# Phase 2 of a four-phase transformer kernel: routing weights spread by DMA from DRAM, gated values kept in PSUM, weight turning and experts in one block

## The diff under test

The second phase is rewritten as `glu_phase`, one block in place of two: the transposes of its weights (`turnW`) stand in the same instruction streams as the first chunk's normalisation and routing. The routing weights, transposed, are stored to a DRAM buffer by a DMA and spread over the partitions by one or more DMAs for each of 14 tiles, into a ring of 7 SBUF tiles; the selector matmuls, their PSUM bank and ScalarE's copies are gone. GpSimd multiplies Silu's result instead of the product; VectorE multiplies in place in PSUM, and the rounding and the subtraction read PSUM. The second up ring has three banks. On VectorE the subtraction of a unit now stands ahead of the next unit's multiplication. The steps of the ranking and the statistics are dealt out one to a unit.

```diff
-            act1 = sb(st, "act1" + tag, [P, 2, CW]) if glu else None
-            HH, HL = (sb(st, n + tag, [P, HD, CW], f32r) for n in ("HH", "HL"))
-            WB = sb(st, "WB" + tag, [P, 2, CW])
-            U1 = Ring(bank[0:2] if glu else bank[0:4], sem(st, "u1_full" + tag), sem(st, "u1_free" + tag))
-            U2 = Ring(bank[2:4], sem(st, "u2_full" + tag), sem(st, "u2_free" + tag))
-            EO = Ring(bank[4:6], None, sem(st, "eo_free" + tag))
-            R = Ring(bank[6:7], sem(st, "r_full" + tag), sem(st, "r_free" + tag), sem(st, "r_high" + tag))
-            WBK = Ring(bank[7:8], sem(st, "wb_full" + tag), sem(st, "wb_free" + tag))
+            FINISH = {5: "back", 6: "add", 7: "stats", 8: "scales"}
+            AHEAD = {0: "norm", 9: "normT", 11: "weights", 12: "logits", 13: "compare", 14: "ties", 15: "ranks",
+                     16: "weigh", 17: "weightsT"}
+            act1 = sb(st, "act1", [P, HD, CW])
+            WB, acc = sb(st, "WB2", [P, SLOTS, CW]), sb(st, "acc2", [P, CW])
+            U1 = Ring(bank[0:2], sem(st, "u1_full"), sem(st, "u1_free"))
+            U2 = Ring(bank[2:5], sem(st, "u2_full"), sem(st, "u2_free"))
+            EO, s_eo = (bank[5], bank[7]), sem(st, "eo_free")
+            R = Ring(bank[6:7], sem(st, "r_full2"), sem(st, "r_free2"), sem(st, "r_high2"))
+            K = Ring(bank[0:6], sem(st, "turn_full"), sem(st, "turn_free"), sem(st, "turn_high"))
+            s_wb = [sem(st, f"wb_landed{k}") for k in range(SLOTS)]
+            wmem, s_stored = nc.dram_tensor("wmem", [2, 1 + ER, CW], fp32, kind="Internal"), sem(st, "weights_stored")
...
                 for v in range(NU):
                     do("up", v, c, q)
-                        if user[s][0] - 1 == v:
-                            do("spread", s, c, q)
-                        if user[s][0] - 1 == v - NU and not last:
-                            do("spread", s, c + 1, 1 - q)
-                    past("hidden", v - TURN)
-                    past("down", v - LAG)
+                    past_unit("split", v - 1)
+                    past_unit("gate", v)
+                    past_unit("down", v - LAG)
...
+                    if v in FINISH and not first:
+                        do(FINISH[v], r_item(c, 0), c - 1, 1 - q)
+                    if v in AHEAD and not last:
+                        do(AHEAD[v], r_item(c, ITEM.get(AHEAD[v], 0)), c + 1, 1 - q)
...
             def run(eng, do, clear=lambda: None):
+                turns = lambda a, b: [do("turnW", n, 0, 0) for n in range(a, min(b, len(items)))]
                 do("norm", 0, 0, 0)
+                turns(0, 5)
                 do("normT", 0, 0, 0)
+                turns(5, 7)
+                do("weights", 1, 0, 0)
+                turns(7, 10)
+                do("logits", 1, 0, 0)
+                for stage in ("compare", "ties", "ranks", "weigh"):
+                    do(stage, 0, 0, 0)
+                do("weightsT", 2, 0, 0)
+                turns(10, len(items))
+                steps(0, 0, True, False, do)
...
             with nc.Block() as block:
+                @block.sync
+                def _(sp):
+                    load(sp)
+                    def spread(c, q):
+                        sp.wait_ge(gates.s_wt, c + 1)
+                        sp.dma_start(wmem[q, :, :], gates.WT[q][:, :]).then_inc(s_begun, 16)
+                        sp.wait_ge(s_begun, 16 * (c + 1))
+                        sp.sem_inc(s_stored, 1)
+                        for s in range(NS):
+                            if s >= SLOTS:
+                                sp.wait_ge(s_gated, gated(c, user[s - SLOTS][-1]))
+                            elif not (isinstance(c, int) and c == 0):
+                                sp.wait_ge(s_gated, gated(c - 1, user[s + SLOTS][-1]))
+                            for e, at, n in pieces[s]:
+                                sp.dma_start(WB[at:at + n, s % SLOTS, :],
+                                             wmem[q, e:e + 1, :].to_broadcast([n, CW])).then_inc(s_wb[s % SLOTS], 16)
+                    spread(0, 0)
+                    with sp.Fori(0, CHUNKS // 2 - 1) as i:
+                        spread(i * 2 + 1, 1)
+                        spread(i * 2 + 2, 0)
+                    spread(CHUNKS - 1, 1)
...
                         elif stage == "down":
-                            pe.wait_ge(s_lo, n + 1)
+                            U2.wait_read(pe, n)
-                        elif stage == "spread":
-                            gates.ready(pe, R, v, c)
-                            WBK.wait_free(pe, c * NS + v)
-                            w, x_ = gates.product(v)
-                            pe.matmul(WBK.bank(0)[:, :], w, x_, start=True, stop=True).then_inc(WBK.full, 1)
...
+                            pe.matmul(to, W3H[0:m, v, :], HH[0:m, v % HD, :], start=v == 0, stop=False)
+                            pe.matmul(to, W3L[0:m, v, :], HH[0:m, v % HD, :], start=False, stop=False)
+                            pe.matmul(to, W3H[0:m, v, :], HL[0:m, v % HD, :], start=False, stop=v == NU - 1).then_inc(s_down, 1)
...
                     def do(stage, v, c, q):
                         n = c * NU + v
                         if stage == "up":
                             m = rows(v)
-                                U2.wait_free(act, n)
-                                U1.wait_full(act, n)
-                                act.activation(act1[0:m, v % 2, :], U1.bank(v)[0:m, :], ACT.Silu).then_inc(U1.free, 1)
-                        elif stage == "hidden":
+                            past(s_hid, act, n + 1 - HD)
+                            U1.wait_full(act, n)
+                            act.activation(act1[0:m, v % HD, :], U1.bank(v)[0:m, :], ACT.Silu).then_inc(U1.free, 1)
+                        elif stage == "split":
                             m = rows(v)
-                            wait_count(act, s_down, n + 1 - HD)
-                            if weighted[v] is None:
-                                U2.wait_read(act, n)
-                            else:
-                                act.wait_ge(s_gated, gated(c, v))
-                            act.copy(HH[0:m, v % HD, :], hid[0:m, v % HD, :]).then_inc(s_hi, 1)
...
+                        if stage == "up" and v in source:
+                            m, s = rows(v), source[v]
+                            U1.wait_read(pool, c * NU + v)
+                            pool.wait_ge(s_wb[s % SLOTS], landed(c, s))
+                            pool.tensor_tensor(act1[0:m, v % HD, :], act1[0:m, v % HD, :], WB[0:m, s % SLOTS, :],
                                                ALU.mult).then_inc(s_gated, 1)
...
                         n = c * NU + v
-                        if stage == "up" and glu:
+                        if stage == "gate":
                             m = rows(v)
-                            wait_count(dve, s_lo, n + 1 - HD)
-                            U1.wait_read(dve, n)
+                            if v in source:
+                                dve.wait_ge(s_gated, gated(c, v))
+                            else:
+                                U1.wait_read(dve, n)
                             U2.wait_full(dve, n)
-                            dve.tensor_tensor(hid[0:m, v % HD, :], U2.bank(v)[0:m, :], act1[0:m, v % 2, :],
-                                              ALU.mult).then_inc(U2.free, 1)
-                        elif stage == "hidden":
+                            to = U2.bank(v)[0:m, :]
+                            dve.tensor_tensor(to, to, act1[0:m, v % HD, :], ALU.mult).then_inc(s_hid, 1)
+                        elif stage == "split":
                             m = rows(v)
-                            wait_count(dve, s_down, n + 1 - HD)
                             dve.wait_ge(s_hi, n + 1)
-                            dve.tensor_tensor(HL[0:m, v % HD, :], hid[0:m, v % HD, :], raw(HH[0:m, v % HD, :]),
-                                              ALU.subtract).then_inc(s_lo, 1)
...
```

More of the change, by code:

```diff
@@ new lines, in glu_phase @@
+        def glu_phase(st, items, rows, W1H, W1L, W2H, W2L, W3H, W3L, gates, load):
+            NU, NS, SLOTS, HD, LAG = NU0, ER + RU, 7, 3, 3
+            user = [[MAIN + MAIN * s + k for k in range(MAIN)] if s < ER else [E0 * MAIN + s - ER] for s in range(NS)]
+            source = {u: s for s in range(NS) for u in user[s]}
+            pieces = [[(1 + s, 0, P)] if s < ER else [(e, at, n) for e, _, n, at in REST_PIECES[s - ER]] for s in range(NS)]
+            NG = len(source)
+            FINISH = {5: "back", 6: "add", 7: "stats", 8: "scales"}
+            AHEAD = {0: "norm", 9: "normT", 11: "weights", 12: "logits", 13: "compare", 14: "ties", 15: "ranks",
+                     16: "weigh", 17: "weightsT"}
+            ITEM = {"normT": 1, "weights": 2, "logits": 2, "weightsT": 3}
+            XH, XL = ([sb(st, f"{n}2{q}", [P, CW], f32r) for q in range(2)] for n in ("XH", "XL"))
```

(142 more changed lines are left out.)

263 lines of the change are left out of this document (75 added, 188 removed).

## What the kernel has to compute

```python
def _swiglu(u, w1, w2, w3):
    h = jnp.einsum('...d,hd->...h', u, w1)
    v = jnp.einsum('...d,hd->...h', u, w2)
    return jnp.einsum('...h,dh->...d', jax.nn.sigmoid(h) * h * v, w3)
...
x = x + _L0_xattn_ref(_layernorm(x, axis=-1), ctx_512, ...)      # phase 1
# phase 2: _L0_ffn_ref(_layernorm(x), ...)
gate = jnp.einsum('bsd,ed->bse', x, Wg) + routing_bias           # E = 8, D = 128
_, top_idx = jax.lax.top_k(gate, K)                              # K = 4
mask = jax.nn.one_hot(top_idx, E, dtype=gate.dtype).sum(-2)
masked_gate = jnp.where(mask > 0, gate, -jnp.inf)
weights = jax.nn.softmax(masked_gate, axis=-1) * mask
out = _swiglu(x, Ws1, Ws2, Ws3)                                  # shared expert, H = 341
h1 = jnp.einsum('bsd,ehd->ebsh', x, W1)
h2 = jnp.einsum('bsd,ehd->ebsh', x, W2)
eo = jnp.einsum('ebsh,edh->ebsd', jax.nn.sigmoid(h1) * h1 * h2, W3)
out = out + jnp.einsum('ebsd,bse->bsd', eo, weights)
```

## Where the time went without the edit

| what | value |
|---|---|
| time, median of 3 runs | 1245.18 us (1245.12 to 1245.33) |
| profiled execution: own time, span | 1243.0 us, 1241.3 us |
| busy over the span: PE, DVE, ACT, POOL | 88%, 74%, 51%, 53% |
| 500 to 600 us: PE, DVE, ACT, POOL busy | 92.48, 73.87, 61.29, 55.85 us |
| granted TensorE clock, 500 to 600 us | 1.00 |
| DMA rate, 500 to 600 us | 1 GB/s |
| DMA rate, 370 to 400 us | 97 GB/s |
| load of names `nat<-in_itok_BxS2xS`, 896 KB | 14.9 us from issue to landing |

### Its profile

How to read it: one execution, slowest core, us unless ns; L and a number is a source line. 1 busy time by engine, 2 the same in 40 slices (tenths; PEclk the granted TensorE clock), 3 DMA queues, 4 the chain that set the end, 5 groups by cost and what they waited for, 6 DMA issues and landing times. The chain is left out here.

```text
span 1241.3 us, 21458 instructions
## 1 busy us (share of the span) xinstructions
PE 1089.0 (88%) x6397; PEld 833.1 (67%) x6399; DVE 912.5 (74%) x1833; ACT 632.8 (51%) x1151; POOL 653.8 (53%) x558
## 2 busy tenths in 40 slices
PE   4899999999985999999999999999749999993675
PEld 3677777777775777777767777778528888882332
DVE  4667676766665687777677677776648999995996
ACT  2344334434433565656666666666425555552665
POOL 4442144224304556565555555656338999886451
PEclk8899999999997999999999999999869999997555
DMA  5600000000003000000000000000090000000001
GB/s 135 166 17 18 7 13 15 7 15 14 6 1 93 1 1 1 1 1 2 1 0 0 1 1 0 0 1 1 18 118 1 1 0 1 0 0 1 17 17 34
DMA packets 55859, 22.60 MB, mean 18 GB/s; under 512 B 36204, under 2 KB 54894, under 8 KB 55790
## 3 DMA queue, kind: packets, MB, share of 16 engines
q1 hardware_dynamic: 54526, 20.98, 8.0%
q10 hardware_dynamic: 1264, 0.85, 0.3%
HBM read 19.73 MB, written 2.10 MB: 18 GB/s over the span
## 5 line engine op out<-in xcount | busy, mean ns | idle before, releaser
L974 POOL TENSOR_TENSOR hid<-hid,WB 128x512 f32<-128x512 f32 (+1 forms) x176 | 255.8, 1465 | 207.3 <-DVE hid L995 193.3
L1001 DVE TENSOR_TENSOR HL<-hid,HH 128x512 fp32r<-128x512 f32 x192 | 175.6, 915 | 99.9 <-ACT HH L947 97.6
L947 ACT CAST HH<-hid 128x512 fp32r<-128x512 f32 x192 | 119.6, 623 | 102.4 <-POOL hid L974 96.6
L636 POOL TENSOR_TENSOR QB<-QH,one 128x512 bf16<-128x512 f32 x64 | 64.9, 1041 | 189.2 <-ACT QH L594 189.0
L995 DVE TENSOR_TENSOR hid<-bank,act 128x512 f32<-128x512 f32 x192 | 131.0, 683 | 18.2 <-ACT act L935 11.1
L935 ACT ACTIVATE act<-bank 128x512 f32<-128x512 f32 x192 | 115.0, 599 | 33.7 <-PE bank L889 27.6
L1472 ACT ACTIVATE HH<-bank 128x512 fp32r<-128x512 f32 x128 | 76.8, 600 | 82.5 <-PE bank L1433 81.6
L889 PE MATMUL bank<-XH,W2H 128*128 128x512 f32 x192 | 77.6, 404 | 18.3 <-DVE hid L995 18.3
L1225 POOL TENSOR_TENSOR masked<-same,chl 128x512 fp32r<-128x512 f32 x64 | 84.0, 1314 | 17.0 <-DVE same L1216 17.0
L954 ACT COPY WB<-bank 128x512 f32<-128x512 f32 x112 | 65.5, 585 | 47.2 <-POOL hid L974 37.0
L1514 DVE SCALAR_TENSOR_TENSOR HL<-bank,HH 128x512 fp32r<-128x512 f32 x128 | 83.6, 681 | 3.7 <-ACT HH L1472 3.4
(11 more groups left out here) (257 smaller groups left out, 2811.4 us busy)
## 6 DMA issues: line engine op xcount, KB each, us to landing
X<-in_x SPq DMA_DIRECT2D x4, 512.0 KB, 9.7
st_t<-in_ctx SPq DMA_DIRECT2D x16, 128.0 KB, 2.8
st_v<-in_ctx SPq DMA_DIRECT2D x64, 32.0 KB, 2.2
nat<-in_L_ffn_W SPq DMA_DIRECT2D x4, 512.0 KB
out<-X SPq DMA_DIRECT2D x8, 256.0 KB, 2.3
cn<-in_ctx SPq DMA_DIRECT2D x2, 896.0 KB, 12.9
nat<-in_itok_BxS2xS SPq DMA_DIRECT2D x2, 896.0 KB, 14.9
nat<-in_L_ffn_W SPq DMA_DIRECT2D x1, 1024.0 KB
```

What stands on the lines that cost most here:

```text
L947: act.copy(HH[0:m, v % HD, :], hid[0:m, v % HD, :]).then_inc(s_hi, 1)
L974: pool.tensor_tensor(hid[0:m, v % HD, :], hid[0:m, v % HD, :], WB[0:m, s % 2, :], ALU.mult).then_inc(s_gated, 1)
L1001: dve.tensor_tensor(HL[0:m, v % HD, :], hid[0:m, v % HD, :], raw(HH[0:m, v % HD, :]), ALU.subtract).then_inc(s_lo, 1)
```

## On the chip

Faster: a run takes 3.9% less time than it did.

The changed kernel took 1196.76 us (median of 4 runs, 1196.07 to 1197.33), the kernel before 1245.26 us in the same comparison: the ratio is 0.9607 (95% interval 0.9591 to 0.9624), 48.5 us faster. The profiled execution has a span of 1194.9 us.

The account below looks back on a forecast made before the run. The prediction took TensorE to bound phase 2, with the VectorE and ScalarE loop just at its pace. Eight chunks save 38 us and the start perhaps 5 us: 1245 - 43 = 1202 us, 1172 to 1232 us in 8 cases of 10.

Parts of the forecast that it names:

- TensorE is the engine that sets the phase, and 14 matmuls fewer are 3.3 us a chunk: Phase 2: TensorE is nearest to full; taking the 14 spread matmuls off it removes 3.3 us a chunk.
- A chunk falls from 60.0 to about 55.3 us, eight save 38 us: Phase 2: TensorE's floor of about 53 us plus 2 us of side steps gives about 55.3 us a chunk, saving 38 us.
- The sum of 1202 us: Whole kernel: 1245 us less 43 us, from 38 us over eight chunks and perhaps 5 us at the start.
- The loop of VectorE and ScalarE stands at 2.15 us beside TensorE: Phase 2, each unit: multiply, round and subtract take 1.99 us, with handovers perhaps 2.15 us, just TensorE's own pace.
- 2 us a chunk for ranking and statistics that don't fit: Phase 2, VectorE: ranking and statistics fit partly into its hole in the loop; 2 us a chunk allowed for the rest.
- One block saves 5 us at the start: Start of phase 2: transposes and first routing in one block save perhaps 5 us, part lost to queued weight stores.
- The DMA as the way to a slower end: Spreading DMA: 3.67 MB a chunk at 60 GB/s takes 61 us, ending near 1260 us; held unlikely, any slower end 0.15.
- The gain that the prediction put down to shorter waits: Phase 2, TensorE: some 3.5 us a chunk of waits before, such as 1.52 us for VectorE; second ring gets a third bank.

## Afterwards

### Why the prediction held, and which of its terms were off

The largest single cause of the 48.5 us is that the routing weights are no longer spread by TensorE: with the selector matmuls and ScalarE's copies alone taken out of the kernel before (a tile of ones for the weights) it took 1217.57 us, 28.4 us less, 22.9 us of it between the starts of the phase's first and last unit. The second, nearly as large but reached by elimination, is the new gating: the weight goes onto Silu's result and the product stays in PSUM, with a third bank, some 27 us. Dealing the ranking out over the units, with TensorE's transposition of the weights right behind it, gives 12.9 us of it back.

- **TensorE is the engine that sets the phase, and 14 matmuls fewer are 3.3 us a chunk: right.** After the change units start 2.10 us apart, nine matmuls of 0.233 us; 14 matmuls a chunk put back cost 20.7 us, where 26 us was the full price; the phase by itself grew by 22.7 us, because the wait at unit 17 took up the rest, and its first product came 2.0 us earlier in that execution.
- **A chunk falls from 60.0 to about 55.3 us, eight save 38 us: right in size, in part because errors offset each other.** It is 55.13 us: 50.4 us of matmuls where 51.1 us were summed, 2.8 us of transposes and small products where 2 us were estimated, and 2.0 us of waits. From the first to the last unit the phase is 44.9 us shorter, the first chunk being shorter still (52.57 us). The sum of 1202 us lay 5 us above the 1196.76 us measured; what follows the last unit's start is 3.6 us shorter besides, 3.2 us of it up to the next phase's first transposition.
- **The loop of VectorE and ScalarE stands at 2.15 us beside TensorE: too high.** It can close in about 2.0 us (multiplications at 562.39 and 564.41 us in the trace after), and ScalarE's Silu waits 0.65 us a unit for TensorE. With VectorE's old order put back, the multiplication ahead of the subtraction, the time was 1196.66 us, so the loop, which the new order builds, is no limit.
- **2 us a chunk for ranking and statistics that don't fit: near in size, wrong in place.** TensorE's waits are 2.0 us a chunk, but VectorE has the room. The transposition of the weights stands in TensorE's list one unit after the last step of the ranking in VectorE's, and TensorE runs ahead of VectorE, so it stops 1.6 us for the weights: unit 17 takes 4.87 us. With the ranking in two steps at units 11 and 12 and the transposition left at unit 17, the kernel took 1183.87 us and unit 17 2.46 us. Dealing out costs 12.9 us, 11.0 us of it in the phase by itself, a price that the prediction did not see. Whether a later place for the transposition would save it as well was not tried.
- **One block saves 5 us at the start: the step that missed, by about half.** With two blocks put back the kernel took 2.5 us more: the first product came 29.9 us after the first phase's last addition, 26.7 us with one block, and the first unit took 2.45 us in place of 1.47 us, at a granted clock of 0.50 (the lower level, 1.2 GHz) from 405 to 410 us. Against the kernel before, the first product came no earlier (26.7 us in place of 26.6 us), since the change also puts the first chunk's ranking and transposition ahead of it, where they used to run behind it, and TensorE stands 5.6 us for the weights there. The first chunk, which no longer holds that ranking, is 8.5 us shorter, where the next six are 5.1 to 6.7 us shorter. A part of that is the clock: the granted clock from 405 to 410 us was 0.70 before, where TensorE had stood still for 7.4 us up to 400.5 us, and is 1.00 after, where it transposes weights until 404.8 us; the first unit, six matmuls in both, took 2.71 us before and takes 1.47 us after.
- **The DMA as the way to a slower end: rightly held unlikely.** A tile lands in 3.2 us, the phase moves 67 to 70 GB/s, and GpSimd never waited for one.

The gain that the prediction put down to shorter waits has a cause that it did not name. The prediction named the third bank, but the kernel before without the spread, given a third bank, did not move (1217.48 us): TensorE's 17.6 us of waits for the multiplication and 10.7 us for the subtraction became 29.9 us on the subtraction. With GpSimd's normalisation of the next chunk moved from unit 6 to unit 0 as well it took 1213.52 us. From there to the changed kernel with its ranking in the same two steps, 1183.87 us, are 29.6 us (the phase by itself 27.5 us). Those two differ in the gating, in what feeds it (the weights by DMA and a different copy of them), in the joined blocks (2.5 us) and in VectorE's order (nothing where it was tried). The statistics and the transposition of the weights also stand elsewhere, but units 5 to 8 take 8.7 and 8.8 us together, and the unit with the transposition 2.44 and 2.46 us. Most of the 29.6 us is therefore the gating, by elimination. In the old form GpSimd stood behind the product, between VectorE's two operations on it, and a ranking of some 3 us in VectorE's list ran through to TensorE: units 14 to 16 at 4.0, 3.2 and 3.0 us. In two of the eight chunks, each after a turn of the loop over pairs of chunks, VectorE also stood still for some 2.6 us and unit 2 took 3.9 us; for what it stood still the trace doesn't show. In the new form GpSimd works ahead of the product and three banks hold what TensorE has finished: the same lump costs 1 us, and unit 2 takes 2.1 us in every chunk. With two banks the changed kernel takes 1221.39 us, so the new form needs the third. How much of it is the place of the multiplication and how much the shorter operations was not tried apart. The new form gives something back, too: a unit without a wait takes 2.10 us in it and 2.07 us in the old form without the spread, which by an estimate from these two figures is some 5 to 6 us over 191 units; the cause stays open.

Told as one chain of runs, the gain is 28.4 us (spread), 0.1 us (bank by itself), 4.0 us (normalisation) and 29.6 us (gating and what goes with it), less 12.9 us (ranking dealt out). Each step starts from the run in which the one before it ended, so that they add up is no check on them, and in another order they have other prices: the matmuls put back into the changed kernel cost 20.7 us and not 28.4 us.

### What to carry to other kernels

When an engine that is nearly full does a chore that a DMA can do, price the chore by its share of that engine's stream: here 14 of 230 matmuls a chunk were 21 to 28 us. What a buffer more is worth depends on how long one is held: the third bank gave 0.1 us to the old form, whose bank is free after the multiplication, and 24.6 us to the new, which holds it until the subtraction has read it. Before spreading a side task over the steps of a loop, look where its result is picked up and which engine runs ahead: a pick-up by the leading engine just behind the last step cost more here (12.9 us in all) than a lump that the buffers absorb.

### What the runs showed of the hardware

VectorE operations with both inputs in SBUF stretched here while GpSimd ran, as a 32-column one from 0.19 to 1.28 us; the subtraction with one input in PSUM did not (0.69 us). A timeline of the old form (spread gone, three banks, normalisation at unit 0), and then the same small operation and the subtraction in the changed kernel with the ranking in two steps:

```profile
610.91 1.66 POOL L968 TENSOR_TENSOR hid<-hid,WB 128x512 f32<-128x512 f32 x1 [4.33 <-DVE hid L992]
611.34 1.28 DVE L1152 SCALAR_TENSOR_TENSOR w_raw<-w_raw,exps 128x32 f32<-128x32 f32 x1
```

```profile
595.59 2.54 POOL L1053 TENSOR_TENSOR act<-act,WB 128x512 f32<-128x512 f32 x2 [3.94 <-ACT act L1017]
...
596.02 0.69 DVE L1084 TENSOR_TENSOR HL<-bank,HH 128x512 fp32r<-128x512 f32 x1 [1.02 <-ACT HH L1022]
...
598.13 0.19 DVE L816 SCALAR_TENSOR_TENSOR w_raw<-w_raw,exps 128x32 f32<-128x32 f32 x1
```

The 32-column operation lasts 1.28 us when it starts under GpSimd's multiplication, and ends with it (612.62 and 612.57 us); started as GpSimd ends, it takes 0.19 us. The subtraction that reads PSUM takes its 0.69 us in the middle of GpSimd's work, and on the pages its mean went from 915 to 691 ns, GpSimd's multiplication from 1465 to 1292 ns. The Trainium skill, page "SBUF — State Buffer", section "Who interferes with whom", says that a VectorE instruction with two SBUF inputs contends with a GpSimd instruction that reads SBUF, and that one with at most one SBUF input outside the two-port modes does not; these traces agree, with 1.28 against 0.19 us and the subtraction's 0.69 us.

The same page of the Trainium skill, section "SBUF: two separate sides", says that whichever of the two starts first has the shared ports for its whole instruction while the other blocks; the operation of 1.28 us agrees, as it ended 0.05 us after GpSimd's. The section also says that a DMA isn't slowed by a compute operation, nor the other way round. The traces agree for one direction: with 67 to 70 GB/s of transfers GpSimd's last operation of a normalisation took 1040 ns, and 1040 ns in the old form with the weights left out and three banks, where 1 GB/s moved. The other direction no run here shows.
